# Mix stage written out, expert weights split inside it, and two stores issued by ScalarE

## The edit

- In attention 2 of the 48 `p_lo` subtractions of an item move from GpSimd to VectorE, both 512 columns wide. In the last item SyncE, ScalarE and VectorE also load and split the output projection and router weights, and load the first two pieces of w1, the first x tile and the first three context tiles.
- Mix has no device loop. The addition of the residual moves from VectorE to GpSimd; the masks and the high part of `zs` move from VectorE to ScalarE; the transposes of `w_cols` go from four to one per batch. w1 and w2 come in 16 pieces of 1024 columns, split by ScalarE (high) and GpSimd (low) during the tiles.
- The store of `x1` and the store of the normalised columns (now one transfer in place of two, to a layout by tiles) are begun by ScalarE's queue.
- The block `load_experts` is gone; a2, b1_lora and b2_lora are split at the start of the experts stage, which takes over buffers of the mix stage.

```diff
 # attention
+    LO_ON_DVE = tuple(FG0 + 2 * GT * h + GT - 1 for h in (0, 2))
+    SPLIT_AT = (4, 8, 12, 16, 20)
 # gpsimd
             for n in range(NC * ITEMS):
+                if n % NC in LO_ON_DVE:
+                    continue
 # scalar, last item
+                    if i == ITEMS - 1 and c in SPLIT_AT:
+                        raw, hi, lo = early.split_jobs()[SPLIT_AT.index(c)]
+                        nc.scalar.activation(hi, raw, ACT.Copy).then_inc(early.w_hi, 1)
 # vector
+                if 2 <= n < NC * ITEMS and (n - 2) % NC in LO_ON_DVE:
+                    lo_part(n - 2)
 # sync, last item
+                        sp.dma_start(early.piece_slot(j), early.piece(j, w1, w2)[0]).then_inc(early.piece_loaded[j], 16)
+                    sp.dma_start(early.x_in[:, 0], x[0:P, :]).then_inc(early.x_loaded[0], 16)
+                        sp.dma_start(early.ctx_in(a), ctx_rows[a * P:(a + 1) * P, :]).then_inc(early.ctx_loaded[a], 16)
 # mix, sync
-            sp.dma_start(w_raw[:], w_o.rearrange("(c p) o -> p c o", p=P)).then_inc(w_loaded, 16)
...
-                    sp.dma_start(x1_rows[bass.ds(t.n * P, P), :], x1[:, t.u % 2]).then_inc(x1_stored[t.u % 2], 16)
...
-                    for a_ in range(2):
-                        sp.dma_start(xnT_cols[:, a_, :, bass.ds(c.n * P, P)], xnT[:, c.u % 2, a_].bitcast(F32)).then_inc(xnT_stored[c.u % 2], 16)
 # mix, gpsimd
+                if real(t):
+                    coefficients(0, t)
+                if real(t - 1):
+                    coefficients(1, t - 1)
+                if real(t):
+                    nc.gpsimd.tensor_tensor(x1[:, t % 2], x1[:, t % 2], x_in[:, t % 2], ALU.add).then_inc(x1_ready, 1)
+                for half in range(2):
+                    j = piece_at(t, half - 1)
+                    if j is not None:
+                        piece_low(j, half)
 # mix, scalar
+                if real(t - 1):
+                    act.wait_ge(x1_ready, t)
+                    nc.scalar.dma_start(x1_rows[(t - 1) * P:t * P, :], x1[:, (t - 1) % 2]).then_inc(x1_stored[(t - 1) % 2], 16)
+                j = piece_at(t, -1)
+                if j is not None:
+                    nc.scalar.activation(hi, src, ACT.Copy).then_inc(piece_hi, 1)
...
+                if real(c):
+                    act.wait_ge(xT_lo, c + 1)
+                    nc.scalar.dma_start(xnT_tiles[c].rearrange("p a c k -> p (a c k)"),
+                                 xnT[:, c % 2].rearrange("p a c k -> p (a c k)").bitcast(F32)).then_inc(xnT_stored[c % 2], 16)
 # mix, vector
-                    nc.vector.tensor_tensor(x1[:, u], x_in[:, u], attn[:, u], ALU.add).then_inc(x1_ready, 1)
 # program
-            load_experts(nc, wts, t["w1"], t["w2"], t["a2"], t["b1_lora"], t["b2_lora"])
```

More of the change, by code:

```diff
@@ L481, in attention_phase, with lo_count @@
     LAG, RP, SB, FB = 8, 16, 2, 4
+    LO_ON_DVE = tuple(FG0 + 2 * GT * h + GT - 1 for h in (0, 2))
     SHIFT1_AT, SHIFT0_AT = 3, FG0 + 3
+    SPLIT_AT = (4, 8, 12, 16, 20)
+    def lo_count(n):
+        i, c = n // NC, n % NC
+        on_dve = sum(1 for j in LO_ON_DVE if j <= c)
+        return i * len(LO_ON_DVE) + on_dve if c in LO_ON_DVE else i * (NC - len(LO_ON_DVE)) + c + 1 - on_dve
     def last_chunk(m):
@@ L610, in _ @@
                     spread(i + 1, 0)
+                else:
+                    sp.wait_ge(early.w_lo, len(SPLIT_AT))
+                    for j in range(2):
+                        sp.dma_start(early.piece_slot(j), early.piece(j, w1, w2)[0]).then_inc(early.piece_loaded[j], 16)
+                    sp.dma_start(early.x_in[:, 0], x[0:P, :]).then_inc(early.x_loaded[0], 16)
+                    for k in range(2 * NG):
+                        sp.wait_ge(ctx_stored[k], 16 * (HG // 2))
+                    for a in range(3):
+                        sp.dma_start(early.ctx_in(a), ctx_rows[a * P:(a + 1) * P, :]).then_inc(early.ctx_loaded[a], 16)
                 store(i, 0)
@@ L810, in at_least @@
         return not isinstance(self.n, int) or self.n >= k
[L813 to L824, removed]
 def written_out(total, unroll, after, step):
@@ L905, in mix_phase, with real, batch @@
         block = s.block()
[L909 to L915, removed]
+        STEPS = range(-2, NT + 2 * BT + 2)
+        PIECES = EarlyMix.PIECES
+        def real(n):
+            return 0 <= n < NT
+        def batch(t, lag):
+            b = (t - lag) // BT
+            return b if (t - lag) % BT == 0 and 0 <= b < NB else None
@@ new lines, in rr, with w_slot, z_slot, piece_at @@
+        def rr(b):
+            return ps_r[:, b % 2, 0:BT * RW].rearrange("p (t r) -> p t r", r=RW)
+        def w_slot(b):
+            return (BT + 1) * b % 2
+        def z_slot(b, k):
+            return ((BT + 1) * b + 1 + k) % 2
+        def piece_at(t, lag):
+            j = (t - lag) // 2
+            return j if (t - lag) % 2 == 0 and 0 <= j < PIECES else None
+        def piece(j):
+            src, part = early.piece(j, w1, w2)
+            return raw[:, j % 2], part(wts, 0), part(wts, 1)
@@ L956, in _ @@
-            pipelined(sp, step=step, **STAGES)
+            def step(t):
+                a, d = t + 4, t + 1
+                if real(a) and a >= 3:
+                    sp.wait_ge(cT_in_psum, a - 2)
+                    sp.dma_start(early.ctx_in(a), ctx_rows[a * P:(a + 1) * P, :]).then_inc(ctx_loaded[a % 3], 16)
+                if real(d) and d >= 1:
+                    if d >= 2:
+                        sp.wait_ge(x1_ready, d - 1)
+                    sp.dma_start(x_in[:, d % 2], x[d * P:(d + 1) * P, :]).then_inc(x_loaded[d % 2], 16)
+                if t == 0:
+                    sp.dma_start(br_sb[:], b_r.partition_broadcast(P)).then_inc(consts_loaded, 16)
+                    sp.dma_start(iota_sb[:], iota8.partition_broadcast(P)).then_inc(consts_loaded, 16)
+                j = piece_at(t, -3)
+                if j is not None and j >= 2:
+                    sp.wait_ge(piece_lo, 2 * (j - 1))
+                    sp.dma_start(early.piece_slot(j), early.piece(j, w1, w2)[0]).then_inc(piece_loaded[j % 2], 16)
+                if t == 2 * PIECES - 1:
+                    sp.wait_ge(piece_lo, 2 * PIECES)
+                    for k in range(2):
+                        sp.dma_start(raw[k * ER:(k + 1) * ER].rearrange("p b f -> p (b f)"), b1_lora).then_inc(b1_loaded, 16)
+                b = batch(t, 12)
+                if b is not None:
+                    sp.wait_ge(w_out, b + 1)
+                    sp.dma_start(w_rows[:, b * BT * P:(b + 1) * BT * P].rearrange("k (t p) -> k t p", p=P), wT[:]).then_inc(wT_stored, 16)
+                for h in range(2):
+                    b = batch(t, 12 + h)
+                    if b is not None:
+                        for k in (2 * h, 2 * h + 1):
+                            m = b * BT + k
+                            sp.wait_ge(z_out, m + 1)
+                            sp.dma_start(zm_tiles[m], zT[:, k % 2]).then_inc(z_stored[k % 2], 16)
@@ L957, in _ @@
+            for t in STEPS:
+                step(t)
             for u in range(2):
                 sp.wait_ge(x1_stored[u], 16 * (NT // 2))
[L959 to L965, removed]
+                sp.wait_ge(xnT_stored[u], 16 * (NT // 2))
+                sp.wait_ge(z_stored[u], 16 * (NT // 2))
@@ L967, in _ @@
+            sp.wait_ge(wT_stored, 16 * NB)
+            sp.wait_ge(b1_loaded, 32)
         @block.gpsimd
         def _(pool):
+            neg_half, eps, neg_one = (norm_consts[:, k:k + 1] for k in range(3))
             nc.gpsimd.memset(w_cols[:], 0.0).then_inc(cols_zeroed, 1)
-            def coefficients(j, t):
-                layer_norm_coefficients(nc, pool, norm_consts, mean_var[:, j, t.u % 2], coef[:, j, t.u % 2],
-                                        stats_ready[j], eps_added[j], rstd_ready[j], shift_ready[j], t.n + 1)
@@ L975, in step, with coefficients @@
-            def step(t):
[L976 to L982, removed]
+            def coefficients(j, n):
+                var_eps, neg_mean, rstd, shift = (coef[:, j, n % 2, k:k + 1] for k in range(4))
+                pool.wait_ge(stats_ready[j], n + 1)
+                nc.gpsimd.tensor_tensor(var_eps, mean_var[:, j, n % 2, 1:2], eps, ALU.add)
+                nc.gpsimd.tensor_tensor(neg_mean, mean_var[:, j, n % 2, 0:1], neg_one, ALU.mult).then_inc(coef_steps[j], 1)
+                pool.wait_ge(coef_steps[j], 3 * n + 1)
+                nc.gpsimd.tensor_tensor(rstd, var_eps, neg_half, ALU.pow).then_inc(coef_steps[j], 1)
+                pool.wait_ge(coef_steps[j], 3 * n + 2)
+                nc.gpsimd.tensor_tensor(shift, neg_mean, rstd, ALU.mult).then_inc(coef_steps[j], 1)
@@ new lines, in step @@
+            def step(t):
+                a, c = t + 2, t - 2
+                b = batch(t, 8)
+                if b is not None:
+                    act.wait_ge(centred_ready, b + 1)
+                    nc.scalar.activation(small["expd"][:], small["centred"][:], ACT.Exp).then_inc(exp_ready, 1)
```

(203 more changed lines are left out.)

372 lines of the change are left out of this document (122 added, 250 removed).

## What the kernel has to compute

```python
x = x + _layernorm(_attn(_layernorm(x), w_q, w_k, w_v, w_o))      # block mask, 16 heads of 32, rope
x = x + _layernorm(_ffn(_layernorm(x), ...))
# _ffn
probs = softmax(x @ W_r.T + b_r); w_topk, idx_topk = top_k(probs, 2)          # 8 experts
base1 = x @ W1.T + b1                                                        # 512 -> 2048
u1 = einsum('nd,erd->ner', x, A1)                                            # rank 8
for k in range(2):
    oh = one_hot(idx_topk[:, k], 8)
    h = gelu(base1 + (u1 * oh[:, :, None]).reshape(N, 64) @ B1_rf * 2.0)
    u2 = einsum('nf,erf->ner', h, A2)
    y = h @ W2.T + b2 + (u2 * oh[:, :, None]).reshape(N, 64) @ B2_rf * 2.0
    res = res + w_topk[:, k:k + 1] * y
```

## Where the time went without the edit

| | |
|---|---|
| time of the profiled execution | 2336.66 us |
| its span from first to last instruction | 2334.9 us |
| busy PE / DVE / ACT / POOL | 2098.3 / 1590.7 / 1126.3 / 915.0 us |
| mean granted TensorE clock | 0.952 |
| bytes moved by DMA | 248.17 MB |

### Its profile

The page is one execution under the profiler, slowest core; times in us unless marked ns, Lnnn a source line. Parts: engine busy times, 40 slices in busy tenths (PEclk is TensorE's granted clock), DMA queues, the critical chain, the costliest instruction groups (busy, mean ns, idle before and its releaser), DMA issues. The chain is left out here.

```text
span 2334.9 us, 42129 instructions
## 1 busy us (share of the span) xinstructions
PE 2098.3 (90%) x14976; PEld 1725.9 (74%) x14976; DVE 1590.7 (68%) x3508; ACT 1126.3 (48%) x2247; POOL 915.0 (39%) x1419
## 2 busy tenths in 40 slices
PE   6999959999999999777875299999999999999997
PEld 5777736666666666456764288888888888888886
DVE  6666638989898989356664566666666666666665
ACT  4343324666666666433343444444444444444443
POOL 3555425999999999822221000000000000000001
PEclk9999977999999999889987699999999999999998
DMA  5555565353444443066665711122111111111100
GB/s 198 186 180 178 171 187 142 104 137 104 131 115 127 118 128 84 26 181 176 198 195 157 215 30 40 40 55 55 55 51 55 55 55 55 55 51 50 55 24 32
DMA packets 198708, 248.17 MB, mean 106 GB/s; under 512 B 18848, under 2 KB 136608, under 8 KB 197872
## 3 DMA queue, kind: packets, MB, share of 16 engines
q1 hardware_dynamic: 198512, 245.63, 36.1%
HBM read 146.31 MB, written 96.63 MB: 104 GB/s over the span
## 5 line engine op out<-in xcount | busy, mean ns | idle before, releaser
L624 POOL TENSOR_TENSOR b_p_lo<-b_prob 128x512 f16<-128x512 f32 (+3 forms) x768 | 609.8, 833 | 53.1 <-ACT b_prob L649 53.1
L649 ACT ACTIVATE b_prob<-b_ps_second 128x512 f32<-128x512 f32 (+3 forms) x768 | 376.8, 491 | 207.8 <-PE b_ps_second L751 190.5
L1521 PEld LDWEIGHTS e_ps_h<-e_xT,f_w 128*128 128x128 f32 x3072 | 399.0, 188 | 78.0 <-issue 54.4
L1521 PE MATMUL e_ps_h<-e_xT,f_w 128*128 128x256 f32 x3072 | 405.1, 280 | 54.6 <-DMA e_z_lo<-zm_cols 54.0
L1410 ACT ACTIVATE e_h<-e_ps_h,e_b_sb 128x256 f32<-128x256 f32 x512 | 241.0, 471 | 421.6 <-PE e_ps_h L1531 421.5
L1550 PE MATMUL e_ps_y<-f_w,e_h_hi 128*128 128x512 f32 x1024 | 362.3, 394 | 0.0
L765 PEld LDWEIGHTS b_ps_ctx<-b_v,b_prob 128*128 128x128 bf16 x2304 | 183.0, 98 | 197.8 <-POOL b_p_lo L624 119.2
L751 PE MATMUL b_ps_second<-b_qT,b_kT 128*128 128x512 f32 (+3 forms) x768 | 325.1, 424 | 2.7 <-DMA b_qT<-b_stage 2.4
L1455 DVE TENSOR_TENSOR e_h<-e_h,e_wk 128x256 f32<-128x256 f32 x256 | 107.7, 421 | 306.4 <-ACT e_h L1410 306.2
L665 DVE TENSOR_REDUCE b_pmax<-b_ps_first 128x1 f32<-128x512 f32 (+3 forms) x512 | 284.2, 580 | 45.9 <-PE b_ps_first L734 44.5
L1419 ACT ACTIVATE e_h_hi<-e_h 128x256 fp32r<-128x256 f32 (+1 forms) x512 | 266.4, 520 | 85.2 <-DVE e_h L1457 85.2
(11 more groups left out here) (145 smaller groups left out, 3485.9 us busy)
## 6 DMA issues: line engine op xcount, KB each, us to landing
qk_cols<-a_qk_sb SPq DMA_DIRECT2D x128, 256.0 KB
b_qT<-qk_cols SPq DMA_DIRECT2D x192, 128.0 KB, 2.9
b_kT<-qk_cols SPq DMA_DIRECT2D x192, 128.0 KB, 3.2
xnT_cols<-c_xnT SPq DMA_DIRECT2D x64, 256.0 KB, 3.3
e_xT<-xnT_cols SPq DMA_DIRECT2D x32, 512.0 KB, 4.8
v_rows<-a_v_sb SPq DMA_DIRECT2D x32, 388.0 KB, 5.9
b_v<-v_rows SPq DMA_DIRECT2D x16, 776.0 KB, 4.8
a_x_sb<-x SPq DMA_DIRECT2D x16, 512.0 KB, 5.7
```

The costliest lines, as they stand in the source:

```text
L624: nc.gpsimd.tensor_tensor(p_lo[:, r, :w], prob[:, r, :w], high_half(r)[:, :w], ALU.subtract).then_inc(lo_ready, 1)
L649: nc.scalar.activation(prob[:, n % RP, :w], ps_second[:, n % SB, :w], ACT.Exp, scale=SCALE).then_inc(exp_ready, 1)
L1521: nc.tensor.matmul(ps_h[:, b, 0:G], wts.w1[:, w_, c, cols], xT[:, u, x_, c], start=first, stop=False, skip_group_check=True)
```

## Forecast, written ahead of the run

It took attention as bound by GpSimd and mix by the wait from statistics to coefficients to normalised tile. Savings of 16 + 12 + 24 + 37 = 89 us gave 2247 us; it predicted 2246 us, range 2210 to 2278.

## On the chip

Run time went down by 5.0%.

The changed kernel takes 2218.14 us, the median of 4 runs (2217.48 to 2219.82), against 2336.22 us for the kernel before on the same chip: a ratio of 0.9495, 95% interval 0.9479 to 0.9512, 118 us less.

What follows compares the result with a forecast made beforehand.

Steps and rivals of the forecast that it cites:

- its sign: Whole kernel: chances 0.95 faster by over 0.2%, 0.02 within, 0.03 slower.
- Attention, 16 us forecast: Attention, bound by GpSimd: moving 2 of 48 subtractions to VectorE shortens the stage by only some 16 us.
- The step from 25 to 16: Attention: about 25 us off GpSimd's work, but TensorE's busy 96% lets the stage shorten by only some 16 us.
- The passage from attention to mix, 12 us forecast: Between attention and mix: weights split and context tiles loaded in the last item, 12 of 15 idle us go.
- Mix, 24 us forecast: Mix: some 0.9 us a tile for 32 tiles, 28 us, less two more drain steps, 24 us.
- The mechanism named: Mix, 8.1 us a tile: no engine fills that; the wait is the chain from statistics to coefficients to normalised tile.
- TensorE's own 6.3 to 7.2 us: Mix: pace a tile expected with the chain written out, the residual on GpSimd and a later second norm.
- The loading stage, 37 us forecast: Loading stage, 40 us and another 7 without matmul: weights arrive inside mix, about 10 stay, 37 us go.
- The experts stage was said to stay: Experts stage: no change in its time, 0 us in the sum.
- The feared case: Mix: ScalarE, in order, stalls at its issues and waits for stores; 3 us a tile more, 96 us, time 2344 us.

## Looking back

### Why the prediction was right in its sign and in most terms, and what it mis-sized

The main cause of the measured 118 us is the order of VectorE's instructions in mix; the next largest part, 42 us, is the loading stage, whose work moved into mix. Before, VectorE took the statistics of a tile and then waited 2.4 us a tile (38.4 us in 16 tiles) for GpSimd's coefficients and ScalarE's normalised tile of the same statistics, to add the residual. Now the second statistics of an older tile follow, and GpSimd adds the residual meanwhile. Mix went from 274.9 to 216.5 us, 58 us and half of the whole; with only that wait put back, and no work, the changed kernel took 2286 us and mix 284 us, a tile 7.8 us as in the kernel before in place of 5.7. What this run shows is that the wait is enough to lose the gain. It is not exactly the old wait: it was up to 4.0 us long there, with a split of the weights within the longest, and mix became 9.5 us longer than in the kernel before. That parting the round trip alone, with none of the other edits, would have brought all of it in the kernel before was not tried: there the second norm would have to move by a step too.

The forecast was 2246 us, range 2210 to 2278, and the time of 2218 us lies near the range's lower end. Of the 30 us by which the sum fell short mix made 34; the errors of the other stretches, up to 8 us each, nearly cancel, to 5 us the other way.

Point by point (89 us forecast in sum, 118.7 measured):

- Attention, 16 us forecast: GpSimd is busy all the time, 2 of 48 chunks less are at least 4% or some 25 us off its work, and a TensorE busy 96% of the time lets only 16 through. It was 15.5 us in the traces. With the two chunks given back to GpSimd attention took 613.6 us in place of 595.9 and the kernel 13 us more, so that GpSimd holds this stage is shown. The step from 25 to 16 was right by luck: GpSimd did not save 25 us, and the stage got all of what it saved. GpSimd's subtractions took 17.8 us less than with the chunks given back, the stage 17.7 us less; GpSimd is still busy for all 60 us of the window, and TensorE for 56.49, where it was 57.66. The 32 subtractions that left were worth some 33 us (32 times 1043 ns), but those that stayed became slower, those of 512 columns 1079 ns in place of 1043 (first with the chunks given back, then the changed kernel). What slowed them no run isolates:

```profile
L645 POOL TENSOR_TENSOR b_p_lo<-b_prob 128x512 f16<-128x512 f32 x384 | 390.9, 1043 | 52.3 <-ACT b_prob L670 52.3
L645 POOL TENSOR_TENSOR b_p_lo<-b_prob 128x512 f16<-128x512 f32 x352 | 371.3, 1079 | 52.0 <-ACT b_prob L670 52.0
```

- The passage from attention to mix, 12 us forecast, 8.6 measured. Weights and first tiles were ready; what is left is 4.1 us between the last product with v and the first transpose, at the blocks' boundary.
- Mix, 24 us forecast, 58.4 measured: the term that was mis-sized. The mechanism named (the chain from statistics to coefficients to the normalised tile) was right; the size failed at the pace taken for the freed tiles. The forecast expected "TensorE's own 6.3 to 7.2 us" in place of 8.1; 6.3 is TensorE's busy time before, 38.82 of 50 us at 8.1 us a tile, and for 7.2 no row is named. Its sum went by the slow end, 0.9 us a tile, which gave 28 us less 4 for draining. By the fast end the same sum would have been 1.8 us a tile, some 58 us less 4, close to what came. The tiles then ran at 5.7 us, below the range: TensorE's busy time before was not what TensorE needs either. With nearly the same products it fell to 5.4 us a tile (47.08 of 50 us at 5.7 us a tile). In the output projection a product was recorded at 442 ns before, with a mean granted clock of 0.86 and 0.93 in the two windows of 50 us from 1100 to 1200 us (full speed is 2.4 GHz, the lower level 1.2 GHz, so these are mixtures), and at 406 ns afterwards with the clock at 0.97. How much of that is the clock and how much other waiting was not separated.
- The loading stage, 37 us forecast, 42.4 measured. The two big weights are split inside mix, where GpSimd is now busy 38.68 of 50 us and the DMA share is 0.82. TensorE, at 47.08 of 50 us, has little left to lose to it, but no run left the pieces out of mix, so their price there is not measured.
- The experts stage was said to stay and lost 7.8 us. Of these 7.2 us fall into its start: from the first `e_ps_h` to the first `e_ps_u` it is 15.9 us (1200.2 to 1216.1) where it was 8.7 (1326.7 to 1335.4). Taken together with the loading stage, 42.4 less 7.2 us, that is 35.2 us against the 37 forecast. The chain of waits of the changed kernel, in start, length and piece, points to the cause:

```profile
1198.04 3.39 SPq L1430
1201.48 0.60 SPq L1430
1202.12 0.58 SPq L1431
1202.75 3.80 DMA e_b_sb<-b
1206.54 0.52 ACT f_b L1484
1207.06 2.24 issue
1209.30 1.28 ACT L1493
1210.60 0.48 ACT k_raw L1493
```

The small matrices and the biases are now the last to be asked for at the start of the stage, and ScalarE splits the small matrices before its first gelu, so TensorE waits 5.89 us for that gelu. The row of 1.28 us is the loading of ScalarE's table, which took as long before the first gelu of the kernel before; the 2.24 us ahead of it ("issue") the profile does not explain. No run moved those loads; this is read from the trace alone.

The feared case, that ScalarE stalls in order at its two transfers and carries 3 us into every tile, did not come: with both stores begun by SyncE again the kernel took 2222.5 us, a ratio of 0.9505 to the kernel before where the changed one has 0.9495, with intervals that overlap. Which queue begins the two stores is worth nothing that can be measured here. The Trainium skill, DMA: Bandwidth & Descriptors, section "Issuing engines are not separate DMA queues", says that starting transfers from several engines saves only the time of starting them; this pair of times agrees. Nor did two other edits of mix count for much, each tried alone: the kernel before with its loop written out kept its time (ratio 0.9994), and the changed kernel with the addition back on VectorE, in the new order, lost nothing (2215.1 us). The masks, the high part of `zs`, the transposes of `w_cols` and the new layout of the columns were not tried alone.

### What to carry to other kernels

On an engine that runs in order, look for the pair in which an instruction's result goes out to other engines and the next instruction needs what comes back: its wait, times the tiles, is a price that no share of busy time shows, and another tile's work put between takes it away. In a stage held by waits, do not take the busy time of the engine behind them for its floor: here TensorE's fell from 6.3 to 5.4 us a tile once the wait was gone. Before crediting a shift of work between engines, try the shift alone and the order alone.

### What the runs showed of the hardware

VectorE's small routing operations grew where GpSimd worked beside them. `c_equal` from `c_probs` (128x32) took 192 ns in the kernel before and 815 ns in the mean of 8 in the changed one, `c_probs` 192 and 640 ns; the reduction `c_total`, with one input, stayed at 176 and 178 ns. In the timelines of the changed kernel, VectorE's operation ends where GpSimd's ends (1070.07 + 1.29 = 1071.36 and 1070.09 + 1.33 = 1071.42 us). One input did not keep every operation short, though: `c_twice` from `c_hot` (128x32), which multiplies one tile by a constant, grew from 181 to 818 ns in the mean of 8, and ends at 1031.23 us where a GpSimd subtraction ends at 1031.19 us:

```profile
1069.66 0.18 DVE L1140 TENSOR_REDUCE c_total<-c_expd 128x4 f32<-128x32 f32 x1
...
1070.09 1.33 DVE L1142 TENSOR_TENSOR c_probs<-c_expd,c_recip 128x32 f32<-128x32 f32 x1
```

```profile
1070.07 1.29 POOL L1018 TENSOR_TENSOR c_x<-c_x,k_x_in 128x512 f32<-128x512 f32 x1
```

```profile
1030.03 1.20 DVE L1158 TENSOR_SCALAR c_twice<-c_hot 128x32 f32<-128x32 f32 x1
```

```profile
1029.91 1.28 POOL L1008 TENSOR_TENSOR f_w<-k_raw,f_w 128x512 fp32r<-128x512 f32 x1
```

The Trainium skill, SBUF — State Buffer, section "Who interferes with whom", says that a VectorE instruction with two inputs in SBUF and a GpSimd instruction that reads SBUF share a port, and that the one that starts second waits for the first to finish. The rows of `c_probs` agree; that sentence does not cover `c_twice`. The rows also bear on where the addition should stand: it takes 1.32 us on GpSimd and 0.76 us on VectorE (means of 32). With it on VectorE that `c_equal` was back at 192 ns, but `c_probs`, beside GpSimd's splitting of the weights, stayed at 642 ns, and the `c_equal` from `c_rest` rose from 192 to 601 ns. The time of the kernel did not change beyond its interval.
